# Graph attention layer: the first step's weights in two pieces, and the second step's mask in two halves

## What was changed

Step 0's weights, and the r that they need, are made in two pieces of 512 rows. The mask of step 1 is made as two halves: the first stands between the two pieces of step 0, the second between the two pieces of step 1. TensorE takes step 0 as it takes steps 1 to 3. SyncE waits for three counts of `first_mask` in place of two.

```diff
-R_PIECES = (slice(0, FIRST), slice(ROWS - FIRST, ROWS), slice(FIRST, ROWS - FIRST))
+HALVES = (slice(0, HALF), slice(HALF, ROWS))
...
-            sp.wait_ge(first_mask, PAIR)
+            sp.wait_ge(first_mask, PAIR + 1)
...
-            def first_rows(piece):
+            def first_rows(half):
 
                 act.wait_ge(rows_kept, 2)
-                nc.scalar.activation(early_r[:, R_PIECES[piece]], r[:, R_PIECES[piece]], ACT.Exp, bias=early_q_bias[:],
+                nc.scalar.activation(early_r[:, HALVES[half]], r[:, HALVES[half]], ACT.Exp, bias=early_q_bias[:],
                                      scale=-(1.0 - ALPHA)).then_inc(r_raw, 1)
...
             first_rows(1)
-            first_rows(2)
             scale_y(1).then_inc(y_ready, 1)
...
-            def first_mask_of(k):
+            def first_mask_of(k, cols):
 
                 dve.wait_ge(first_adj[k], 16)
-                nc.vector.tensor_scalar(mask_ring[:, 0, k], adj_ring[:, 0, k], 0.0, CUT, ALU.is_gt, ALU.mult).then_inc(first_mask, 1)
-
-            first_mask_of(0)
+                nc.vector.tensor_scalar(mask_ring[:, 0, k, cols], adj_ring[:, 0, k, cols], 0.0, CUT, ALU.is_gt, ALU.mult
+                                        ).then_inc(first_mask, 1)
+
+            first_mask_of(0, slice(0, ROWS))
...
-            for piece, cols in enumerate(R_PIECES):
-                dve.wait_ge(r_raw, piece + 1)
-                last = piece == len(R_PIECES) - 1
-                weigh_piece(0, cols).then_inc(p_ready if last else piece_ready, 1)
-                if piece == 0:
-                    first_mask_of(1)
+            dve.wait_ge(r_raw, 1)
+            weigh_piece(0, HALVES[0]).then_inc(piece_ready, 1)
+            first_mask_of(1, HALVES[0])
+            dve.wait_ge(r_raw, 2)
+            weigh_piece(0, HALVES[1]).then_inc(p_ready, 1)
             dve.wait_ge(first_mask, 2)
-            for k in range(1, HALVED):
+            weigh_piece(1, HALVES[0]).then_inc(piece_ready, 1)
+            first_mask_of(1, HALVES[1])
+            dve.wait_ge(first_mask, 3)
+            weigh_piece(1, HALVES[1]).then_inc(p_ready, 1)
+            for k in range(PAIR, HALVED):
...
-                if k == 0:
-                    pe.wait_ge(y_ready, 1)
-                    for piece in range(2):
-                        pe.wait_ge(piece_ready, piece + 1)
-                        add_up(0, k, range(R_PIECES[piece].start // P, R_PIECES[piece].stop // P), y3[:, k, 0:YW], True)
-                    pe.wait_ge(r_raw, 3)
-                    tiles = range(R_PIECES[2].start // P, R_PIECES[2].stop // P)
-                elif k < HALVED:
+                if k < HALVED:
                     pe.wait_ge(y_ready, k + 1)
-                    pe.wait_ge(piece_ready, k + 2)
-                    add_up(0, k, range(TILES // 2), y3[:, k, 0:YW], False)
+                    pe.wait_ge(piece_ready, k + 1)
+                    add_up(0, k, range(TILES // 2), y3[:, k, 0:YW], k == 0)
                     tiles = range(TILES // 2, TILES)
```

More of the change, by code:

```diff
@@ L580, in late_rows @@
                 act.wait_ge(bias_ready, 1)
-                act.wait_ge(r_raw, len(R_PIECES))
+                act.wait_ge(r_raw, len(HALVES))
                 nc.scalar.activation(r[:, 0:ROWS], r[:, 0:ROWS], ACT.Exp, bias=q_bias[:], scale=-(1.0 - ALPHA)).then_inc(late_r_raw, 1)
@@ L736, in _ @@
                     dve.wait_ge(mask_ready, 2)
-                for half in range(2):
-                    cols = slice(half * HALF, (half + 1) * HALF)
+                for half, cols in enumerate(HALVES):
                     if k == PAIR:
```

## The computation

```python
h = x @ W                                   # x: 4096 x 128, W: 128 x 128
s1, s2 = h @ a1, h @ a2
e = leaky_relu(s1[:, None] + s2[None, :], 0.2)
att = softmax(where(adj > 0, e, -1e12), axis=1)   # adj: 4096 x 4096 int32
x = layernorm(x + elu(att @ h), axis=-1)
```

## Baseline

| | before |
|---|---|
| median of 3 runs | 252.66 us (252.03 to 253.12) |
| profiled execution, its own time | 252.63 us |
| its span | 250.8 us |
| PE busy | 244.0 us, 97% |
| DVE busy | 218.1 us, 87% |
| ACT busy | 148.8 us, 59% |
| granted clock of TensorE | 0.995 |
| idle of PE in front of L1032 that a release by DVE ended | 0.3 us |
| chain that ended last: PE L1032 | 86% of the span |

### One profiled run, no edit

One profiled execution on the slowest core, in us unless ns is written; L12 is line 12 of the kernel. 1 busy time (PEld: TensorE's weight loads), 2 busy tenths in 40 slices (PEclk: granted clock), 3 DMA queues, 4 the chain that ended last, 5 costly groups with the idle time before them and its releaser, 6 DMA issues.

```text
span 250.8 us, 5487 instructions
## 1 busy us (share of the span) xinstructions
PE 244.0 (97%) x2142; PEld 241.0 (96%) x2142; DVE 218.1 (87%) x345; ACT 148.8 (59%) x138; POOL 60.2 (24%) x55
## 2 busy tenths in 40 slices
PE   8999999999999999999999999999999999999991
PEld 6899999999999999999999999999999999999991
DVE  1399989999999999997779999996769999997874
ACT  4599989896773096567453844484563753530352
POOL 0003024798004925100005005000003005100252
PEclk9999999999999999999999999999999999999997
DMA  7999999999999479999998696879988495200011
GB/s 216 392 421 359 423 397 365 395 405 426 422 418 423 175 286 371 394 428 429 421 352 307 231 400 248 330 267 417 359 316 304 161 412 189 84 3 0 1 54 33
DMA packets 12723, 75.46 MB, mean 301 GB/s; under 512 B 1424, under 2 KB 2464, under 8 KB 4640
## 3 DMA queue, kind: packets, MB, share of 16 engines
q1 hardware_dynamic: 11088, 69.67, 70.9%
q0 software_dynamic: 1472, 5.26, 5.4%
q10 hardware_dynamic: 144, 0.26, 0.4%
HBM read 73.07 MB, written 2.11 MB: 300 GB/s over the span
## 4 chain that ended last, share of the span: by engine, by line
PE 90%; DVE 3%; ACT 2%; POOL 2%; issue 2%; POOLq 0%; DVEq 0%
PE ps L1032 86%; PE ps L989 2%; PE ps L979 1%; POOL rstd L452 1%; PE ps L1000 1%; DVE resid L947 1%; ACT exp_h L644 1%; DVE stats L955 1%; DVE part_sum L941 0%; ACT early_r L504 0%; ACT res L653 0%; POOL minus_mean L448 0%; DVE p_ring L721 0%; DVE moments L959 0%; POOL var_eps L447 0%
## 5 line engine op out<-in xcount | busy, mean ns | idle before, releaser
L1032 PE MATMUL ps<-y,p_ring 128*128 128x129 f32 (+1 forms) x1984 | 223.9, 275 | 0.3 <-DVE p_ring L721 0.3
L1032 PEld LDWEIGHTS ps<-y,p_ring 128*128 128x128 f32 x1984 | 222.6, 192 | 0.8 <-issue 0.4
L716 DVE SCALAR_TENSOR_TENSOR p_ring<-r,q,mask_ring 128x1024 f32<-128x1024 f32 x108 | 141.3, 1356 | 12.7 <-PE ps L1032 12.6
L529 ACT ACTIVATE mask_ring<-adj_ring 128x2048 bf16<-128x2048 int32 x62 | 117.9, 1909 | 55.6 <-DVE p_ring L716 48.1
L415 POOL TENSOR_TENSOR h_new<-num,scale 128x1024 f32<-128x1024 f32 x3 | 14.4, 4796 | 81.7 <-issue 64.5
L370 POOL TENSOR_TENSOR y<-y 128x512 f32<-128x512 f32 x5 | 8.8, 1779 | 31.1 <-ACT y L516 20.7
L716 DVE SCALAR_TENSOR_TENSOR p_ring<-early_r,early_q,mask_ring 128x1024 f32<-128x1024 f32 x12 | 16.3, 1395 | 0.0
L542 ACT ACTIVATE exp_h<-h_new 128x1024 f32<-128x1024 f32 x3 | 3.2, 1058 | 16.8 <-POOL h_new L415 16.8
L639 ACT ACTIVATE open_h<-ps 128x128 f32<-128x128 f32 (+1 forms) x6 | 1.8, 305 | 13.7 <-DVE floored L925 13.7
L424 POOL TENSOR_SCALAR var_eps<-moments 128x8 f32<-128x8 f32 x3 | 3.5, 1156 | 22.8 <-DVE moments L818 22.8
L989 PEld LDWEIGHTS ps<-weights,xT 128*128 128x128 f32 x64 | 7.9, 198 | 0.8 <-DVE y L683 0.5
(11 more groups left out here) (110 smaller groups left out, 102.8 us busy)
## 6 DMA issues: line engine op xcount, KB each, us to landing
adj_ring<-adj SPq DMA_DIRECT2D x63, 1024.0 KB, 7.6
x_sb<-x_rows POOLq DMA_DIRECT2D x4, 512.0 KB, 7.5
xT<-x_c SPq DMA_DIRECT2D x3, 512.0 KB, 5.9
r<-r_dram POOLq DMA_DIRECT2D x3, 512.0 KB, 4.3
out<-res POOLq DMA_DIRECT2D x3, 512.0 KB, 6.3
adj_ring<-adj SPq DMA_DIRECT2D x2, 512.0 KB, 7.7
out<-res SPq DMA_DIRECT2D x5, 64.0 KB, 1.6
xT<-x_head ACTq DMA_DIRECT2D x1, 256.0 KB, 3.2
```

What stands on the lines that cost most here:

```text
L529: nc.scalar.activation(mask_ring[:, s], adj_ring[:, s], ACT.Relu, scale=OPEN).then_inc(mask_ready, 1)
L716: nc.vector.scalar_tensor_tensor(p_tile, rows, q_col, m, ALU.max, ALU.min).then_inc(p_ready, 1)
L1032: m = nc.tensor.matmul(sums_of(c, k, n)[:, 0:YW], p_of(c, k)[:, n * P:(n + 1) * P], y_tile, start=(first and slot == 0), stop=True, skip_g ...
```

## Measured

The edit hardly moved the run time (+0.35%).

The changed kernel took 253.50 us (median of 20 runs, 252.28 to 254.16) against 252.32 us for the kernel before (median of 20). The ratio is 1.0035 with a 95% interval of 1.0024 to 1.0046, so it is slower by about 0.9 us (0.0035 x 252.32). The ratio is not that of the two medians, which lie 1.18 us apart; the means of the runs lie 0.92 us apart, without one run of the kernel before that took 256.25 us and stands apart from the others. The profiled executions agree: they took 253.58 and 252.63 us, and the span is 251.7 us against 250.8 us.

A forecast was written before the change was run, and what follows sets the result against it. TensorE was taken to bound the kernel; its 0.2 us gain would be spent in an existing wait and VectorE's 0.15 us delay passed on. Sum: 252.66 + 0.1 to 0.15, so 252.8 us, likely range 252.2 to 253.3 us.

The forecast's parts named there:

- a shift in the first 21 us reaches the end: TensorE, busy 97% of the span, carries any delay or advance in the first 21 us to the end almost unchanged.
- The last piece of step 0 comes 0.2 us earlier: VectorE begins it at about 15.05 instead of 15.25 us; TensorE resumes at about 15.93 instead of 16.14 us.
- The half mask in the queue costs 0.35 us: On VectorE, three weight pieces plus half a mask take 2.43 us, ending at 17.48 us against 17.33 us before.
- the way to the other side: Half a mask costs less than assumed and the earlier start survives: 252.4 us; faster by over 0.5% had chance 0.02.
- TensorE already waits for step 2's second half: TensorE waits about 0.13 us for weights ending at about 19.77 us; this spends the 0.2 us gain, passing on 0.15 us.
- The sum stopped there: The whole kernel: 252.66 us plus 0.1 to 0.15 us, from VectorE's delay to steps 2 and 3, giving 252.8 us.

## Looking back

### Why the prediction was right in its direction and too small in its size

The forecast was 0.1 to 0.15 us more and a likely range of 252.2 to 253.3 us; the kernel became about 0.9 us slower, and its 253.50 us lie above the range. The chance of 0.95 was given to a change of less than 0.5%, and that came true.

The main cause of the measured 0.9 us: VectorE's weights of step 4 now start behind GpSimd's product for y of steps 12 to 15 instead of ahead of it, take 2.07 us instead of 1.28 us, and make TensorE wait. With only the order of these two instructions turned in the kernel before, the stretch from the h tiles at 12.1 us to the last h tile behind step 6 (15.88 us before, 16.81 us changed) grew by 0.65 us; with only GpSimd held back in the changed kernel, 0.70 of its 0.93 us came back. What is left, 0.23 us, goes with the longer queue of VectorE, whose weights of steps 2 and 3 still come about 0.3 us later there.

- **TensorE bounds the kernel, and a shift in the first 21 us reaches the end.** Right: the two profiles are 0.94 us apart at 28 us and still 0.94 us apart at the start of the group of 1504 matmul records at 61 us; the whole profiled executions differ by 0.95 us.
- **The last piece of step 0 comes 0.2 us earlier.** Right: it starts at 15.08 us instead of 15.25 us. With the two pieces alone and the mask left whole, this gave 0.19 us back up to step 6 in the profile, while the time of the whole kernel did not move measurably (ratio 0.9996, 0.9980 to 1.0012).
- **The half mask in the queue costs 0.35 us, so steps 2 and 3 come 0.15 us later.** Right in kind, too small in size. Half of the columns take 0.42 us where all take 0.69 us, so two halves cost 0.15 us more than the whole, and the weights behind the second half start 0.45 us after it. Three pieces of weights and a half mask took 2.53 us (15.08 to 17.61 us) where the forecast had 2.43 us, and steps 2 and 3 came 0.29 us later. This also closes the way to the other side that the prediction named, a half mask that costs less. The place matters more than the price: before, the whole mask (13.99 to 14.68 us) was made while VectorE would otherwise have waited for ScalarE's second piece of r, which was done at about 14.6 us. The change leaves a wait of 0.18 us for ScalarE there and puts half of the mask where nothing is waited for.
- **TensorE already waits for step 2's second half, so the gain is lost there and the delay is passed on.** Right, and read from a count of records within a group that shows no wait: with GpSimd held back, which leaves the rest of the change, the stretch is 0.23 us longer than before and not shorter. In the changed kernel a wait shows one half earlier than forecast, in front of step 2's first half (0.25 us, at 19.08 us). Where VectorE is not delayed, in the kernel with the two pieces and the whole mask, the gain of 0.19 us passes through.
- **The sum stopped there: +0.10 to 0.15 us.** This is the step that failed. It followed VectorE's delay to steps 2 and 3 and put the steps behind them at nothing, without a reason. By VectorE's and TensorE's times alone they look safe: weights take 1.28 us, and TensorE needs about 1.79 us for a step (16 records at about 0.112 us). But the sum did not ask what else starts in that stretch. GpSimd's product is released by ScalarE, which the change made 0.16 us earlier, and had started only 0.12 us behind VectorE's step 4. VectorE came 0.29 us later and GpSimd 0.17 us earlier, so the order turned, and a margin of 0.12 us became 0.34 us the other way. At step 4 the hold-up of 0.8 us (2.07 - 1.28) meets weights that TensorE needs about 0.3 us after they would have been ready; before, it fell on step 5, whose weights took 1.92 us, were done at 24.28 us and were taken up by TensorE at 24.39 us. The direction was not luck, since a loss of 0.23 us is left with the order put right. But about two thirds of the loss came by a path that the prediction did not have.

The Trainium skill has the rule for this pair, in "SBUF — State Buffer", section "Who interferes with whom": a VectorE instruction with two SBUF inputs contends with a GpSimd instruction that reads SBUF, and "Issue order, not op shape, decides who blocks." The traces agree: VectorE's step 4 took 1.28 us ahead of GpSimd and 2.07 us behind it, and GpSimd's product 1.33 to 1.46 us ahead and 2.07 us behind. That the shared port is what holds the second one up is the page's account; the runs here show the exchange of times with the order and did not test another cause of it.

The traces also say what "first" means. In all six kernels GpSimd's product starts while one of VectorE's weight instructions is under way, and ends 0.90 to 0.92 us after the end of that instruction: 22.29 and 21.39 us in the changed kernel, 23.20 and 22.29 us before, 24.49 and 23.57 us with GpSimd held back. The next weight instruction of VectorE is the long one in all six, 1.92 to 2.07 us. So GpSimd's 1.33 us hold a wait too, for the last piece of step 3. What the order of the starts decides is which of VectorE's instructions comes next behind GpSimd and pays.

One limit: the shares of 0.70, 0.23, 0.65, -0.19 and 1.12 us come from one profiled execution each. The ratios of whole runs go the same way (1.0018 with GpSimd held back, 1.0020 with only the order turned, 1.0041 with only the mask halved), but their intervals are some 0.3 to 0.4% wide and could not have split the loss alone. The means of the runs repeat the split: they lie 0.92 us above that of the kernel before for the whole change, 0.34 us with GpSimd held back, 0.63 us with only the order turned, -0.07 us with the two pieces alone and 1.09 us with only the mask halved.

### What to carry to other kernels

Before moving work on VectorE or ScalarE by a few tenths of a microsecond, look for GpSimd instructions that start near VectorE's two-input ones (here those that make the weights from r and a mask), and note who is first and by how much. A margin as small as 0.12 us is part of the schedule: release GpSimd from the VectorE instruction that must not be held up, so that the order does not hang on two engines' arrival. Here that took 0.70 us off, because the VectorE instruction that then paid, step 6's, was one TensorE did not need yet. And work that fills a wait is free only where it stands; split in two, its second half is paid in full (0.45 us here) if nothing is waited for at its new place.

### What was not expected of the hardware

- A queue of VectorE instructions with no gap does not keep GpSimd out. GpSimd's product started at 20.96 us, during VectorE's group of three that ended at 21.39 us, and the next VectorE instruction, started at 21.30 us, was the one held up.
- The hold-up shows in no wait. It is inside the busy time of the second instruction (2.07 us for one that takes 1.28 us), so VectorE looks busy, and only the duration of the single instruction beside its neighbours gives it away.
- One execution of each of the six kernels reaches the same mark of TensorE, before any edited code, between 11.80 and 12.77 us. For effects under half a per cent, a stretch between two marks of the trace tells more than the whole time.
